# Sixty-three more indirect gathers and 32 single-row fetches ahead of the layers of a graph network

### What is the reference?

```python
for l in range(3):
    hx = h @ W_node[l]
    ef = relu(edge_attr @ W_e1[l] + b_e1[l]) @ W_e2[l] + b_e2[l]
    xi, xj = hx[dst], hx[src]
    a = sigmoid(relu(concat([xi, xj, edge_attr]) @ Wa1[l] + ba1[l]) @ Wa2[l] + ba2[l])
    out = segment_sum(a * (xj + ef), dst, n) + bias[l]
    out = layer_norm(out) * ln_g[l] + ln_b[l]
    h = (relu(out) if l < 2 else out) + h
return x + h
```

### Which lines change?

Before the loop over the layers GpSimd waits for the first three sets of indices and then issues 63 more indirect gathers, in 13 groups with a wait for all of a group's landings behind each: ten groups of five with 128, 127, 125, 124, 122, 112, 96, 64, 32 and 16 rows of 512 bytes, then five of 128 rows of 256 bytes, three of 128 rows of 1024 bytes, and five of 128 rows of 512 bytes again. They write slot 3 of `msg_all`. SyncE at the same time reads 32 node numbers from `base_i`, four at a time, and fetches one row of the table for each into slot 2, with one DMA per row. GpSimd waits for these 32 too before its first layer. Nothing reads what was fetched; the layers' own gathers write over it.

```diff
+EXTRA = [(rows, 128, 5) for rows in (128, 127, 125, 124, 122, 112, 96, 64, 32, 16)] + [(128, 64, 5), (128, 256, 3), (128, 128, 5)]
+SINGLES = 32
...
+        s_extra = sem("extra_rows_landed")
+        s_single = sem("single_rows_landed")
...
             sp.wait_ge(s_prep, PREP)
+            mark(sp)
+            for n in range(0, SINGLES, 4):
+                _, nodes = nc.values_load_multi_w_load_instructions(
+                    base_i[0:1, n:n + 4], engines=[mybir.EngineType.SP], min_val=0, max_val=N - 1,
+                    skip_runtime_bounds_check_because="the least dst of a supertile is a node")
+                for j, node in enumerate(nodes):
+                    sp.dma_start(msg[2][n + j:n + j + 1, 0, 0:2 * C],
+                                 table[bass.ds(node, 1)]).then_inc(s_single, 16)
             with sp.Fori(0, L) as l:
...
             total = beyond_total(pool)
+            pool.wait_ge(s_idx, AHEAD)
+            mark(pool)
+            extra = 0
+            for rows, width, many in EXTRA:
+                view = table if width == 2 * C else (
+                    table.rearrange("n (a f) -> (n a) f", f=width) if width < 2 * C
+                    else table.rearrange("(n b) f -> n (b f)", b=width // (2 * C)))
+                for j in range(many):
+                    pool.indirect_dma_start(
+                        out=msg_all[0:rows, 3 * MSG + j * width:3 * MSG + (j + 1) * width], out_offset=None, in_=view,
+                        in_offset=bass.IndirectOffsetOnAxis(ap=idx[0:rows, 0, j:j + 1], axis=0)).then_inc(s_extra, 16)
+                    extra += 16
+                pool.wait_ge(s_extra, extra)
+                mark(pool)
+            pool.wait_ge(s_single, SINGLES * 16)
             with pool.Fori(0, L) as l:
```

### What did one profiled run look like?

The page is one execution under the profiler, slowest core; times in us unless marked ns, Lnnn a source line. Parts: engine busy times, 40 slices in busy tenths (PEclk is TensorE's granted clock), DMA queues, the critical chain, the costliest instruction groups (busy, mean ns, idle before and its releaser), DMA issues.

```text
span 12015.7 us, 167369 instructions
## 1 busy us (share of the span) xinstructions
PE 5925.5 (49%) x29601; PEld 5281.6 (44%) x29602; DVE 4947.1 (41%) x15465; ACT 2372.5 (20%) x6491; POOL 8981.8 (75%) x9460
## 2 busy tenths in 40 slices
PE   4455555555555445555555555544444444444444
PEld 4444444444444444444444444444444444444444
DVE  5344444444444334444444444443344434334334
ACT  2122222222222112222222222211111111111111
POOL 5777777777777677777777777767777777777777
DMA  5222222222222222222222222222222222222222
GB/s 165 78 81 81 81 81 81 81 81 81 80 80 80 76 78 81 81 81 80 80 80 81 80 80 81 80 76 78 79 79 79 79 79 79 79 79 79 79 79 73
DMA packets 783783, 981.13 MB, mean 82 GB/s; under 512 B 464824, under 2 KB 524346, under 8 KB 783353
## 3 DMA queue, kind: packets, MB, share of 16 engines
q0 software_dynamic: 300000, 615.00, 18.3%
q10 hardware_dynamic: 248583, 315.43, 8.4%
q1 hardware_dynamic: 235152, 50.25, 2.1%
HBM read 928.45 MB, written 51.36 MB: 82 GB/s over the span
## 4 chain that ended last, share of the span: by engine, by line
POOL 41%; issue 40%; DMA 8%; PE 4%; DVE 3%; POOLq 1%; DVEq 1%; ACT 1%; SPq 0%; ACTq 0%
POOL msg_all L597 41%; DMA msg_all<-gather_table,idx 8%; PE out_ps L862 4%; DVE ahot L1116 1%; ACT idx L701 1%; DVEq L1125 1%; DVE hot L1097 1%; POOLq L320 0%; POOLq L617 0%; DVE logit L1111 0%; POOLq L616 0%; SPq L460 0%; DVE zw L1105 0%; DVEq L1097 0%; PE zr_ps L842 0%
## 5 line engine op out<-in xcount | busy, mean ns | idle before, releaser
L597 POOL DMA_INDIRECT msg_all<-gather_table,idx x9375 | 8905.1, 950 | 2908.4 <-issue 2776.5
L862 PE MATMUL out_ps<-ahot,msg_all 128*128 128x32 f32 x18750 | 4386.5, 403 | 5523.5 <-DVE ahot L1116 5500.5
L862 PEld LDWEIGHTS out_ps<-ahot,msg_all 128*128 128x128 f32 x18750 | 4139.1, 329 | 6016.9 <-DVE ahot L1116 3369.3
L1092 DVE TENSOR_TENSOR z<-zr_ps,msg_all 128x320 f32<-128x320 f32 x1875 | 922.1, 492 | 6186.7 <-DMA msg_all<-gather_table,idx 6160.8
L747 ACT ACTIVATE msg_all<-zr_ps 128x320 f32<-128x320 f32 x1875 | 819.9, 437 | 3915.3 <-PE zr_ps L855 3914.0
L855 PE MATMUL zr_ps<-right,left_ring 117*128 117x128 bf16 x9375 | 1335.4, 308 | 418.6 <-DVE left_ring L1087 404.2
L752 ACT ACTIVATE a<-logit,cur 128x5 f32<-128x5 f32 x1875 | 561.0, 299 | 4870.7 <-DVE logit L1111 4070.0
L855 PEld LDWEIGHTS zr_ps<-right,left_ring 117*128 117x128 bf16 x9375 | 1095.6, 157 | 510.3 <-issue 472.9
L1105 DVE SCALAR_TENSOR_TENSOR zw<-z,cur 128x320 f32<-128x320 f32 x1875 | 909.7, 485 | 0.0
L1111 DVE TENSOR_REDUCE logit<-zw 128x5 f32<-128x320 f32 x1875 | 901.2, 481 | 0.1
L1087 DVE TENSOR_SCALAR left_ring<-rel_ring,pidx 96x640 bf16<-96x640 int16 x1875 | 836.8, 446 | 42.0 <-DMA right<-p_table 23.2
(11 more groups left out here) (116 smaller groups left out, 1305.6 us busy)
## 6 DMA issues: line engine op xcount, KB each, us to landing
rel_ring<-dst_minus_base ACTq DMA_DIRECT2D x936, 240.0 KB
msg_all<-gather_table,idx POOLq DMA_INDIRECT x9375
right<-p_table SPq DMA_DIRECT2D x1875, 12.0 KB
left_ring<-attr_parts ACTq DMA_DIRECT2D x936, 22.5 KB
left_ring<-attr_parts ACTq DMA_DIRECT2D x939, 7.5 KB
left_ring<-attr_parts ACTq DMA_DIRECT2D x936, 15.0 KB
gather_table<-tabs ACTq DMA_DIRECT2D x98, 128.0 KB, 1.9
p_table<-pparts ACTq DMA_DIRECT2D x98, 96.0 KB, 2.0
```

The costliest lines, as they stand in the source:

```text
L597: pool.indirect_dma_start(out=msg[k][:, j, 0:2 * C], out_offset=None, in_=table, in_offset=bass.IndirectOffsetOnAxis(ap=idx[:, at, j:j + 1 ...
L862: t = pe.matmul(out_ps[:, par, 0:WIN], msg[k][:, j, C:3 * C], ahot[:, par, j, :], start=(j == 0), stop=(j == TILES - 1))
L1092: dve.tensor_tensor(z[:, :, :], z_part(k % 2), msg[k][:, :, 0:C], ALU.add).then_inc(s_zsum, 1)
```

### What were the times without the change?

| | before |
|---|---|
| time, median of 2 runs | 12034.43 us (12032.55 to 12036.31) |
| span of the profiled execution | 12015.7 us |
| its part before the first gather of the layers | 184.0 us |
| GpSimd busy | 8981.8 us, 75% |
| TensorE matmul busy | 5925.5 us, 49% |
| VectorE busy | 4947.1 us, 41% |
| ScalarE busy | 2372.5 us, 20% |

### What happened to the run time?

Run time went up by 1.1%.

The kernel takes 12,164.4 us (median of 2 runs, 12163.76 to 12165.03) against 12034.43 us before: 130.0 us more, a ratio of 1.0107 with a 95% interval of 1.0078 to 1.0136.

What follows compares the result with a forecast made beforehand. GpSimd was taken to bound the kernel from first layer to last, so added work counts whole: 12,034 + 79 (gathers) + 29 (waits) - 4 (fewer rows) = 12,138 us, 8 times in 10 between 12,105 and 12,180.

Steps and rivals of the forecast that it cites:

- The direction: Whole kernel: the change removes nothing and adds gathers, so 12,138 us from 12,034; within 2% 0.92.
- the place: GpSimd before its first gather of the layers: nothing else of the layers can hide what it does there.
- The fourth, what fewer rows do to a gather: New groups with fewer rows: may take less on GpSimd, at most 12 us saved; 4 us taken off.
- 63 gathers at 1.25 us, 79 us: GpSimd before the layers: the 63 new gathers at the usual spacing of 1.25 us take 79 us.
- 13 waits at 2.2 us, 29 us: Behind each of 13 new groups: a wait for the last landing, 2.44 us less 0.30 us, together 29 us.
- The 32 single rows add nothing: SyncE beside GpSimd's new gathers: 32 fetches take some 39 us, less than GpSimd's own hundred, and add nothing.
- The way to over 2% slower: Layers' 9,375 gathers: odd row counts shift the gather queue, 0.04 us more each, about 12,510 us; slower by over 2% 0.06.

### Why was the prediction nearly right, and where it fell short?

The prediction was 104 us of cost (12,138 us from 12,034); the kernel took 130.0 us more, inside the stated range of 12,105 to 12,180 us. The direction, the place and three of the four terms held. The fourth, what fewer rows do to a gather, had the wrong sign, and what it left out is nearly all of the missing 26 us. That the time still lay inside the range is owed to the range's 42 us of room above the sum; no term of the prediction had this cost.

**The main cause: GpSimd's gathers pace the layers, so what GpSimd does before its first gather is added whole.** The 63 new gathers occupy GpSimd for 73.3 us of busy time and 54.7 us of idle time ahead of them. The layers' first gather started at 184.04 us before and at 314.94 us after, 130.9 us later, and the time rose by 130.0 us. (The kernel before took 12,034.43 us beside the change and 12,019.38 us beside the four variants, so each kernel is compared with the runs beside it.) In the change and in four variants of it, the stretch from the first new gather to the layers' first and the time added to the kernel before, as timed beside it, agree each time:

| what stands before the layers | first new gather to the layers' first gather, us | time added, us (the last two: one run each) |
|---|---|---|
| the change | 129.7 | 130.0 |
| without the 32 single rows | 128.4 | 127.1 |
| 128 rows for 127, 125, 124 and 122 | 104.9 | 104.4 |
| the same, with five waits for thirteen | 88.8 | 88.7 |
| other row counts, 113, 122, 123 and 127 among them | 145.9 | 145.8 |

**63 gathers at 1.25 us, 79 us: right for row counts that divide well.** With 128 rows in place of 127, 125, 124 and 122 the new gathers have 58.5 us of busy time, 929 ns each, or 77.4 us with 0.30 us between them, and mostly start 1.21 to 1.25 us apart where they hold 64 to 128 rows.

**13 waits at 2.2 us, 29 us: right for the same row counts.** With 128 rows in these four groups, gathers put side by side with five waits instead of thirteen took 16.1 us less, 2.0 us a wait. The trace before had shown this as the 2.44 us from the end of a gather to its landing, less the usual 0.30 us. Behind the groups of 127, 125, 124 and 122 rows the waits were 9.0 us longer in all.

**The 32 single rows add nothing: right.** They were issued in 17.85 us, less than half of the 39 us that were set down from the layers' loads, beside GpSimd's first groups. Without them and the wait for them the stretch was 1.3 us shorter, no more than waits vary between runs (the one behind the first 128-row group from 2.76 to 3.75 us). They are hidden only because GpSimd is longer at its own work there.

**Fewer rows may save up to 12 us, I take off 4: this is the step that failed.** The term took a gather's time to fall with its rows. It hardly does. With 128 rows in place of 127, 125, 124 and 122 the kernel took 12,123.81 us, 104.4 us over the kernel before beside it, and the stretch ahead of the layers was 24.7 us shorter than with these four odd counts (odd in that they don't fit; two of them are even); 0.9 us of that is a wait behind 128 rows that differed between the two runs. So the four groups cost about 24 us for which the sum had no term: 14.8 us of GpSimd's busy time and 9.0 us of longer waits. With them back at 128 rows the kernel cost what the sum had said (104.4 us against 104). That this is so close is partly luck: the gathers with the 0.30 us between them came to 77.4 us for 79 and the waits to 27.5 us for 29, which stands in for the 4 us taken off, while fewer rows as such saved only about 1 us. What sets a gather's time is how its row count divides: 127 rows take 2.57 us, 113 rows 2.35, 122 rows 1.66, 123 rows 1.41, 125 rows 1.20, 121 rows 1.00, and 126, 120 and 128 rows 0.94 to 0.98 us. All of them lie within 0.05 us of 0.85 us plus 0.0137 us for each of (rows divided by the largest divisor up to 16), which was fitted to the row counts of the change and then met five more row counts, set down beforehand and run in another order. Counts that divide badly also land later: the wait behind the 127-row group was 6.72 us, behind 128 rows in the same place 2.30 us. Where the count divides by 16, fewer rows save little: 0.85 us at 16 rows against 0.94 at 128, about 1 us over all the short groups (63 x 0.944 = 59.5 us against 58.5 measured).

The Trainium skill has the rule, in "DMA: Bandwidth & Descriptors", section "Why a DMA increments its semaphore by 16 and not by 1": a transfer is spread over the largest number of DMA engines up to 16 that divides the slowest dimension (other than 1) of both its sides, with 127 partitions going to one. The trace agrees in the times of these gathers (2.57 us at 127 rows, 0.94 us at 128). The same page of the Trainium skill also tells of some direct copies from GpSimd that escape the rule; no run here has one, and the indirect gathers here do not escape it.

**The way to over 2% slower, a lasting cost of 0.04 us for each of the later gathers: it did not come.** Without the single rows, but with all the odd counts in front, the layers' 9,375 gathers took 11,817.7 us with the idle time ahead of them, against 11,818.9 us with 128 rows in place of the odd counts and 11,813.5 us in the trace before. A lasting 0.04 us on each would have been 375 us. In the trace of the change itself they took 11,832.2 us; since the same row counts gave 11,817.7 us, the row counts are not what made this longer, and what did stays open.

### What carries over to other kernels?

Where one engine paces the kernel from some point on, price whatever is put before that point at its full length, with each wait for a landing as a term of its own (here 2.0 us). Give an indirect gather a row count that divides by 16, or at least by a number from 11 to 15 (121, 126 and 120 rows took 0.97 to 1.00 us): one row fewer, 127 for 128, made a gather 2.7 times as long on GpSimd (2.57 us against 0.94). Pad the rows rather than trim them.

### What did the runs show that was not expected?

- A gather's time on GpSimd follows its rows divided by the largest divisor up to 16, not the rows: 121 rows took 1.00 us, 122 rows 1.66 us, 123 rows 1.41 us.
- Row size hardly matters for GpSimd's own time: 128 rows of 256, 512 and 1024 bytes took 0.94 to 0.96 us each in the kernel after the change.
- The DMA queue moves counts that divide badly in many small packets: 1280 packets for five gathers of 113 rows, 160 for five of 128.
- With 113 and 127 rows close behind each other, two gathers started after 5.43 and 2.13 us of idle time, in place of 0.30 us, without a wait in the program. Why is not settled.
